# Graph attention on one core: the order of the last block's score steps and of one finish

**Trace summary.** How to read it: one execution, slowest core, us unless ns; L and a number is a source line. 1 busy time by engine, 2 the same in 40 slices (tenths; PEclk the granted TensorE clock), 3 DMA queues, 4 the chain that set the end, 5 groups by cost and what they waited for, 6 DMA issues and landing times.

```text
span 1526.8 us, 19347 instructions
## 1 busy us (share of the span) xinstructions
PE 1491.4 (98%) x7254; PEld 724.5 (47%) x7254; DVE 1133.5 (74%) x1915; ACT 697.4 (46%) x869; POOL 116.9 (8%) x103
## 2 busy tenths in 40 slices
PE   7998989999999999999999899999999999999998
PEld 3564544455555454555554344444444444444443
DVE  5666687978878788787877567777777777777774
ACT  2676555554555554445545344333333333333332
POOL 0033000001000010100000000111100001001110
PEclk9999999999999999999999999999999999999999
DMA  9644158577767857696775988666666666667644
GB/s 354 213 179 147 42 144 202 143 196 189 191 150 190 197 142 196 175 207 150 181 190 151 302 239 232 176 176 176 176 176 176 176 172 168 174 169 176 176 124 111
DMA packets 396544, 274.97 MB, mean 180 GB/s; under 512 B 334753, under 2 KB 334753, under 8 KB 396194
## 3 DMA queue, kind: packets, MB, share of 16 engines
q1 hardware_dynamic: 396450, 273.73, 67.8%
HBM read 147.86 MB, written 42.99 MB: 125 GB/s over the span
## 4 chain that ended last, share of the span: by engine, by line
PE 87%; DMA 4%; DVE 4%; ACT 2%; issue 2%; SPq 1%; DVEq 0%; ACTq 0%
PE bank L742 41%; PE bank L684 36%; PE bank L637 5%; PE bank L630 2%; DMA arena<-arena 2%; PE bank L562 1%; DMA arena<-k_scr 1%; PE bank L575 1%; DMA arena<-in_L_gnn_key_dram 1%; SPq L415 1%; DMA arena<-in_L_gnn_Wv_dram 1%; DVE arena L1083 0%; DVE arena L1098 0%; DVE arena L1077 0%; PE bank L592 0%
## 5 line engine op out<-in xcount | busy, mean ns | idle before, releaser
L742 PE MATMUL bank<-arena 128*128 128x512 f16 x3072 | 705.0, 380 | 3.4 <-DMA arena<-arena 3.4
L684 PE MATMUL bank<-arena 128*128 128x512 f16 x2688 | 624.7, 380 | 5.3 <-DMA arena<-k_scr 4.7
L742 PEld LDWEIGHTS bank<-arena 128*128 128x128 f16 x3072 | 300.8, 98 | 367.8 <-DMA arena<-arena 4.4
L684 PEld LDWEIGHTS bank<-arena 128*128 128x128 f16 x2688 | 263.1, 98 | 319.0 <-DMA arena<-k_scr 5.2
L937 ACT ACTIVATE arena<-arena 128x1024 f32<-128x1024 f32 x128 | 135.0, 1054 | 407.3 <-DVE arena L1288 407.3
L945 ACT ACTIVATE arena<-arena,neg_max 128x2048 f32<-128x2048 f32 x64 | 128.0, 2000 | 131.9 <-DVE neg_max L1307 131.9
L1288 DVE SCALAR_TENSOR_TENSOR arena<-arena,c_all 128x1024 f32<-128x1024 f32 x128 | 166.4, 1300 | 19.6 <-DVE arena L1273 3.6
L1300 DVE CUSTOM_DVE_ANT_0 arena<-arena 128x1024 f32<-128x1024 f32 x128 | 158.0, 1235 | 18.4
L1315 DVE SCALAR_TENSOR_TENSOR arena<-arena 128x1024 f16<-128x1024 f32 x128 | 155.7, 1216 | 5.6 <-ACT arena L959 5.6
L1261 DVE SCALAR_TENSOR_TENSOR arena<-bank,inv_qk,arena 128x512 f32<-128x512 f32 x64 | 48.0, 751 | 139.1 <-PE bank L684 139.1
L959 ACT ACTIVATE arena<-arena 128x1024 f16<-128x1024 f32 x128 | 134.1, 1048 | 8.0 <-DMA arena<-arena 7.0
(11 more groups left out here) (163 smaller groups left out, 909.9 us busy)
## 6 DMA issues: line engine op xcount, KB each, us to landing
arena<-in_adj_dram SPq DMA_DIRECT2D x64, 1024.0 KB, 6.2
q_scr<-arena SPq DMA_DIRECT2D x16, 896.0 KB, 6.1
arena<-q_scr SPq DMA_DIRECT2D x16, 896.0 KB, 5.4
arena<-in_L_gnn_value_dram SPq DMA_DIRECT2D x8, 1024.0 KB, 14.5
arena<-in_x_dram SPq DMA_DIRECT2D x16, 512.0 KB, 4.6
arena<-in_L_gnn_key_dram SPq DMA_DIRECT2D x8, 1024.0 KB, 6.7
arena<-in_L_gnn_key_dram SPq DMA_DIRECT2D x32, 256.0 KB, 4.1
o_scr<-arena SPq DMA_DIRECT2D x32, 256.0 KB, 3.0
```

The costliest lines, as they stand in the source:

```text
L684: ins = nc.tensor.matmul(bank[target][:, :], q7[b % 2][:, hq, qo, f * P:(f + 1) * P], k7[u][:, :, ko, hk, f, :], start=(first and i == 0), ...
L742: last = nc.tensor.matmul(bank[O_BANK + r][:, :], pT[j % 2][:, hp, q % 2 * 4 + k, :], v16[:, t, hv, :], start=(t == 0 and i == 0), stop=(t ...
```

**Timings so far.**

| what | us |
|---|---|
| median of 3 runs | 1529.38 |
| lowest, highest | 1528.93, 1530.53 |
| the profiled execution's own time | 1528.58 |
| its span in the profile | 1526.8 |
| TensorE matmuls busy (share of the span) | 1491.4 (98%) |
| VectorE busy | 1133.5 (74%) |
| ScalarE busy | 697.4 (46%) |

**Computes.**

```python
h = jnp.maximum(_layernorm(x, axis=-1), 0.0)
q = h @ Wq.T + bq;  k = key @ Wk.T + bk;  v = value @ Wv.T + bv
scores = jnp.einsum('nd,md->nm', q, k) / (4096 ** 0.5)
adj_scores = scores * adj
adj_scores = jnp.where(jnp.abs(adj_scores) < 1e-05, -1e9, adj_scores)
prob = jax.nn.softmax(adj_scores, axis=-1)
out = x + jnp.einsum('nm,md->nd', prob, v) @ Wm.T + bm
```

**Patch.** In block 31 the score steps are issued in the groups (0, 1), (2), (3), (4, 5), (6), (7), none, none, each ahead of the product step of its turn; score steps 1 to 4 so stand one product step earlier than before, and score steps 5 to 7 two. On VectorE the finish of the first row tile of block 30 moves from step 6, behind the first adjacency multiplication of the second set, to step 7, behind the mask, the last combination and the last adjacency multiplication of block 31. Nothing else differs.

```diff
--- before.py
+++ after.py
@@ -744,10 +744,15 @@
                                                 stop=(t == GT - 1 and i == 2))
                 last.then_inc(s_pv, 1)
 
+
+            IN_TURN = [(s,) for s in range(8)]
+            LAST = [(0, 1), (2,), (3,), (4, 5), (6,), (7,), (), ()]
+
             for B in range(NB + 2):
                 for step in range(8):
                     if B < NB:
-                        scores(B, step)
+                        for s in (LAST if B == NB - 1 else IN_TURN)[step]:
+                            scores(B, s)
                     if B == 0:
                         i = V_EARLY + step
                         if i + 2 < NT:
@@ -1401,7 +1406,8 @@
                         if here:
                             row2(B, 1)
                             times(B, 1, 0)
-                        finish(B - 1, 0)
+                        if B != NB - 1:
+                            finish(B - 1, 0)
                         if keys:
                             kjob_lo(0, 3 + B // 2, 1, 1)
                     if step == 7:
@@ -1409,6 +1415,8 @@
                             mask(B, 1, 0)
                             row1_right(B, 1)
                             times(B, 1, 1)
+                        if B == NB - 1:
+                            finish(B - 1, 0)
                         if B < NR - 2:
                             h_lo(B + 2)
                             h_dots(B + 2)
```

**Estimate beforehand.** TensorE was taken to bound the kernel where the change acts. Idle time of 3.06 us plus 1.7 us of low clock, less 1.6 us of new waits, gave about 3.2 us won: 1526.2 us, range 1525.0 to 1527.9.

**Outcome.** Run time stayed within half a per cent, down by 0.18%.

The changed kernel takes 1525.74 us (median of 14 runs, 1523.66 to 1527.52) against 1528.97 us for the kernel before beside it (14 runs, 1526.58 to 1530.53). The ratio is 0.9982, 95% interval 0.9974 to 0.9989: faster by about 0.2%, 2.8 to 3.2 us by ratio or medians. The forecast was 1526.2 us, 3.2 us won.

A forecast was written before the change was run, and what follows sets the result against it.

The forecast's parts named there:

- The idle time closes: Ahead of the last block's first product on TensorE: the 3.06 us wait for transposed probabilities vanishes.
- The clock comes back: Behind that idle stretch: the granted clock of 0.56 for 3.9 us vanishes, winning 1.7 us.
- The new waits: TensorE ahead of the last score step's end: about 0.26 us for VectorE's combination, about 1.35 us for an eviction.
- the transposes: Last block: the first lands near 1498.6, before TensorE finishes near 1499.2; later ones have 5.2 us each for 4.3.
- Faster or the same: Whole kernel: faster by over 0.2% given 0.52, within 0.2% 0.44, slower by over 0.2% 0.04.

**Why the prediction was right.**

**The main cause.** TensorE has two kinds of steps at the end of the run: score steps of the last block, and product steps of the block before, which were already possible. Before, TensorE ran out of both 3.06 us before the last block's first probabilities were transposed, and the next 3.9 us ran at a granted clock of 0.56. With the change, two product steps of 2.59 us stand behind the last score step and not ahead of it, so they cover the mask, the exponent and the transpose. Both losses, 3.06 + 1.7 us, are gone; 1.6 us come back as new waits for VectorE and ScalarE. Counted from the last block's first score step to the end, the profile has 73.2 us before and 70.0 after. The median went from 1528.97 to 1525.74 us, where 1526.2 was forecast. Of the 0.46 us between them, 0.41 is the base: the forecast counted from 1529.38, the median of three runs.

**The idle time closes.** It was forecast that the last score step ends near 1486.3 us and that TensorE then never runs dry. With the 1.65 us taken into account by which the second profiled execution was ahead in its opening stage, it ended near 1486.2, and 156 matmuls follow in one piece of 33.91 us. It was also forecast that the first transpose is then held by its buffer, until near 1494.1. It was issued at 1492.61, or 1494.3 with the 1.65 us, although its data were ready 1.5 us earlier.

**The clock comes back.** The forecast put 1.7 us on the granted clock after the idle time. With 13 matmuls whose result nobody reads put into the gap of the kernel before, and nothing else changed, the products start at the same distance from the last block's first score step and take 20.89 us in place of 22.58: 1.7 us. The Trainium skill says the same of the mechanism (TensorE: Matmul & The Clock Gate, Part 1: The HAM clock gate): "the default state is throttled, and activity releases the throttle". These traces agree, with 0.56 after the idle time and 1.00 with the gap filled.

**The new waits.** About 0.26 us were forecast for a combination that VectorE reaches no earlier than before, and about 1.35 us for an eviction of ScalarE that comes only 2.3 us earlier. Measured: a score step of 3.00 us in place of 2.75; the eviction ended at 1474.17 where it was 1478.16, 2.3 us earlier with the 1.65 us taken into account; and 18 matmuls that start at 1469.02 and, at 0.2158 us each, would have been followed at 1472.91, where the next start at 1474.22: 1.31 us, of which the profile shows 1.15 as idle. As forecast, this wait did not lower the clock: it is 1.00 in the 3.8 us behind it.

**The step that was mis-sized: the transposes.** The forecast gave each 4.3 us from issue to landing. That left a reserve of 0.6 us on the first, and of 0.9 us on the later ones (5.2 us each for 4.3). In the changed kernel the first three of the last block landed 4.8, 4.7 and 5.0 us after issue, and only the fourth 4.3. A store and two loads of the row were issued just ahead of the first and the third; what lengthened the second is not shown. The weight loads waited 0.28 us for the first and 0.40 us for the third. TensorE lost less than 0.1 us by it, so the sum held, but that was partly luck: the first chunk landed about 0.1 us before TensorE would have stood idle. With the 1.15 us wait cut to 0.21, by an eviction put ahead on ScalarE, the first two transposes landed 5.1 and 5.3 us after issue, and only 0.58 of those 0.94 us reached the end.

**What the prediction did not price: the place of the finish.** The finish is VectorE's merge of one row tile, and it needs a product step that the new order moves back. The forecast counted the order and the finish as one. With the new order and the finish left in its old place, VectorE stands 3.70 us in it, 1.54 us of idle time return, and only 0.9 of the 3.25 us are won (1528.16 us; ratio 0.9996, 0.9987 to 1.0005). With the finish moved and the old order, the stretch of the one execution measured is 2.3 us longer than before: the store and loads behind the finish then stand right ahead of the transpose, which landed 5.1 us after issue in place of 4.2. Neither half is worth much alone.

**Faster or the same.** A gain of over 0.2%, here 3.06 us, was given a chance of 0.52, and a change within 0.2% one of 0.44. The medians differ by 3.23 us, the ratio of 0.9982 (0.9974 to 0.9989) gives 2.8. Which side of 0.2% it lies on these runs do not settle; that it is faster they do.

**What to carry to other kernels.**

At the end of a software pipeline, where the last items have no successor to hide them, let work that is already possible stand behind the last producer rather than ahead of it, and price what the producer will then wait for, engine by engine. When an order is changed on one engine, look for instructions elsewhere that wait for what moved back, here a finish, and move them too. An idle stretch of TensorE can cost more than its length: read the granted clock behind it before putting a price on it.

**What the runs showed of the hardware.**

The granted clock after an idle stretch in these traces: it stayed at 1.00 after 1.15 and 1.54 us; after 3.06 us it was 0.56 on average over 3.9 us. After 4.12 us, with the finish moved alone, it lay at 0.50, the lower of the two levels (1.2 of 2.4 GHz), for 4.4 us and more, by that run's busy time by stretch (PEclk is the third number from the end):

```profile
1501.60:1504.00 2.40, 2.38 (x6) 0.88 (x7) 1.25 (x2) 1.06 (x1) 0.00 (x0) 0.50 0.92 171
1504.00:1506.00 2.00, 2.00 (x6) 0.74 (x5) 1.97 (x3) 1.06 (x1) 0.00 (x0) 0.50 0.00 0
1506.00:1508.00 2.00, 2.00 (x7) 0.69 (x6) 1.55 (x8) 0.21 (x1) 0.00 (x0) 0.60 0.75 260
```

DMA traffic at the same moment does not set it: in the middle row the clock is as low with a DMA share of 0.00, and with the gap of the kernel before filled it was 1.00 with the same share of 0.73 that stood beside 0.56.

A DMA transpose of one chunk (128 partitions, 4 KB each), followed through the last two blocks of all six traces, landed 4.2 to 4.3 us after issue in most cases. It took 4.6 to 5.1 us each time a store and loads of 256 KB had been issued up to 1.7 us ahead of it on the same queue, and 4.7 to 4.8 us in three traces with a load of 1 MB issued 3.3 us ahead. The second transpose of the last block took 4.5 to 5.9 us with no such transfer right ahead; these runs do not show why.
